# The fourth layer's attention: order of the row work, the rotation and the image copy on VectorE and GpSimd

### Which function is being tuned?

```python
q = x @ Wq.T
k, v = jnp.split(x @ Wkv.T, 2, axis=-1)        # 16 images, 256 tokens, 8 heads x 16
q = q * cos + rotate_half(q) * sin
k = k * cos + rotate_half(k) * sin
dots = jnp.einsum('bhid,bhjd->bhij', q, k) * scale
dots = jnp.einsum('bhij,gh->bgij', dots, Wpre)
attn = jax.nn.softmax(dots, axis=-1)
attn = jnp.einsum('bhij,gh->bgij', attn, Wpost)
out = jnp.einsum('bhij,bhjd->bhid', attn, v)
t = t + out @ Wo.T + bo
...
gates = jnp.einsum('bhnd,hde->bhne', _ln_t(t), gate_w)
```

### What does the change do?

On GpSimd the copy of the next image (`l3_h`) becomes the first thing of a step with `s % 4 == 0`, and `row_rs` and `row_keep` go from the start of each step to its end. On VectorE the reciprocal goes behind the maximum, the rotation goes from before the maximum to behind the maximum and the row logits, the row statistics go one step later (from `at[8]` to `at[9]`, before the copy of the mixed tile), and the row normalisation one step later (from `at[9]` to `at[10]`). TensorE's and ScalarE's programs stay as they are.

```diff
 # GpSimd
             def l3_step(*at):
                 cur, prev = at[:2]
-                row_rs(1, row_tile(at[9]))
-                row_keep(1, row_tile(at[10]))
+                if cur is not None and cur[1] % 4 == 0:
+                    b = 2 * cur[0] + cur[1] // 4
+                    if not isinstance(b, int) or b + 1 < B:
+                        if cur[1] == 4:
+                            pool.wait_ge(ln["aTs"], LN_END["aTs"] + cur[0] + 2)
+                        l3_h(b + 1, 1 - cur[1] // 4)
                 if prev is not None:
...
-                    if s % 4 == 0 and more:
-                        if s == 4:
-                            pool.wait_ge(ln["aTs"], LN_END["aTs"] + k + 2)
-                        l3_h(b + 1, 1 - s // 4)
                     if s % 4 == 2 and more:
                         l3_rope(b + 1, 1 - s // 4)
                     if s % 4 >= 2 and more:
                         l3_qx(b + 1, 1 - s // 4, s % 4 - 2)
+                row_rs(1, row_tile(at[9]))
+                row_keep(1, row_tile(at[10]))
 # VectorE
+                if cur is not None:
+                    k, s = cur
+                    m, u, b = 8 * k + s, s % 2, 2 * k + s // 4
+                    more = not isinstance(b, int) or b + 1 < B
+                    dve.wait_ge(l3["sc"], L2_END["sc"] + m + 1)
+                    dve.tensor_reduce(mx3[:, u, :], ps[:, 2 * u:2 * u + 2, :].rearrange("p a (h k) -> p (a h) k", k=HW), AX.X,
+                                      ALU.max, negate=True).then_inc(l3["mx"], 1)
                 if prev is not None:
                     m, u = 8 * prev[0] + prev[1], prev[1] % 2
                     dve.wait_ge(l3["exp"], L2_END["exp"] + 4 * m + 4)
                     dve.reciprocal(rc3[:, u, :], sm3[:, u, :]).then_inc(l3["rc"], 1)
-                if cur is not None:
-                    k, s = cur
-                    m, u, b = 8 * k + s, s % 2, 2 * k + s // 4
-                    more = not isinstance(b, int) or b + 1 < B
-                    if more and s % 4 == 1:
-                        l3_rotary(b + 1)
-                    dve.wait_ge(l3["sc"], L2_END["sc"] + m + 1)
-                    dve.tensor_reduce(mx3[:, u, :], ps[:, 2 * u:2 * u + 2, :].rearrange("p a (h k) -> p (a h) k", k=HW), AX.X,
-                                      ALU.max, negate=True).then_inc(l3["mx"], 1)
                 row_logits(1, row_tile(at[11]))
+                if cur is not None and s % 4 == 1 and more:
+                    l3_rotary(b + 1)
+                if row_tile(at[9]) is not None:
+                    row_stats(1, row_tile(at[9]), l3["t4"])
                 if prev2 is not None:
...
                     row_total(tile8, ps[:, 7, 0:C], tt, l3["t4"])
-                    row_stats(1, tile8, l3["t4"])
-                row_norm(1, row_tile(at[9]))
+                row_norm(1, row_tile(at[10]))
```

### What does the profiler show before the change?

How to read it: one execution, slowest core, us unless ns; L and a number is a source line. 1 busy time by engine, 2 the same in 40 slices (tenths; PEclk the granted TensorE clock), 3 DMA queues, 4 the chain that set the end, 5 groups by cost and what they waited for, 6 DMA issues and landing times. The chain is left out here.

```text
span 1164.0 us, 22912 instructions
## 1 busy us (share of the span) xinstructions
PE 855.8 (74%) x7336; PEld 657.0 (56%) x7336; DVE 727.9 (63%) x1638; ACT 625.5 (54%) x1933; POOL 551.9 (47%) x596
## 2 busy tenths in 40 slices
PE   4778876995899999984005653689999899999417
PEld 2555555773566666663003443478777777777313
DVE  6999983774577777774941000467676676665675
ACT  4899984773687777781002221365555655555100
POOL 4888881556122222221015886465656656654101
PEclk9999997996899999997557776799999999999557
DMA  8600000000000000003102334400000000000202
GB/s 273 170 0 0 0 2 1 1 1 1 1 1 2 0 0 0 0 2 90 55 10 62 53 55 64 108 1 1 2 1 0 0 0 0 1 1 1 73 1 77
DMA packets 44355, 32.32 MB, mean 28 GB/s; under 512 B 2950, under 2 KB 41126, under 8 KB 44294
## 3 DMA queue, kind: packets, MB, share of 16 engines
q1 hardware_dynamic: 38407, 27.10, 8.0%
q0 software_dynamic: 5888, 4.46, 2.8%
HBM read 18.56 MB, written 12.86 MB: 27 GB/s over the span
## 5 line engine op out<-in xcount | busy, mean ns | idle before, releaser
L994 ACT ACTIVATE arena<-ps,arena 128x256 f32<-128x256 f32 x256 | 117.9, 473 | 34.2 <-DVE arena L1490 20.2
L1991 PEld LDWEIGHTS ps<-arena 128*128 128x128 f32 x1024 | 120.7, 192 | 14.7 <-issue 9.9
L1991 PE MATMUL ps<-arena 128*128 128x128 f32 x1024 | 127.9, 278 | 0.3 <-POOL arena L684 0.3
L1964 PE MATMUL ps<-arena,wdn 128*128 128x256 f32 x512 | 123.0, 384 | 3.7 <-POOL wdn L665 3.0
L916 ACT ACTIVATE arena<-ps,arena 128x256 f32<-128x256 f32 x256 | 118.3, 486 | 4.0 <-DVE arena L1274 3.5
L573 POOL TENSOR_TENSOR rrs<-rve,work 128x1 f32<-128x1 f32 x64 | 35.2, 550 | 147.4 <-DVE rve L1234 147.4
L1964 PEld LDWEIGHTS ps<-arena,wdn 128*128 128x128 f32 x512 | 94.6, 193 | 15.4 <-POOL wdn L665 3.5
L1274 DVE TENSOR_REDUCE arena<-ps 128x4 f32<-128x1024 f32 x64 | 78.1, 1222 | 17.5 <-PE ps L1828 17.1
L1490 DVE TENSOR_REDUCE arena<-ps 128x4 f32<-128x1024 f32 x64 | 77.6, 1212 | 14.3 <-PE ps L1964 14.1
L985 ACT ACTIVATE wdn<-ps 128x512 f32<-128x512 f32 x64 | 38.2, 597 | 85.4 <-PE ps L1991 85.4
L684 POOL TENSOR_TENSOR arena<-wpost,arena 128x512 f32<-128x512 f32 x64 | 66.6, 1041 | 31.6 <-DVE arena L1482 31.3
(11 more groups left out here) (304 smaller groups left out, 2228.5 us busy)
## 6 DMA issues: line engine op xcount, KB each, us to landing
rows_d<-big SPq DMA_DIRECT2D x2, 2048.0 KB, 8.7
big<-sums_d SPq DMA_DIRECT2D x4, 768.0 KB, 9.2
big<-in_x SPq DMA_DIRECT2D x4, 512.0 KB, 8.4
sums_d<-wdn SPq DMA_DIRECT2D x1, 2048.0 KB, 10.6
sums_d<-tt SPq DMA_DIRECT2D x1, 2048.0 KB, 15.5
out<-wdn SPq DMA_DIRECT2D x8, 256.0 KB, 2.1
arena<-in_wup SPq DMA_DIRECT2D x8, 170.5 KB, 2.3
wdn<-in_wdn SPq DMA_DIRECT2D x1, 1360.0 KB
```

The source lines that it names most:

```text
L994: act.activation(p3[:, u, h, :], ps[:, 2 * u + h // 2, (h % 2) * HW:(h % 2 + 1) * HW], ACT.Exp, bias=mx3[:, u, h:h + 1], accum_out=sm3[:, ...
L1964: ins = pe.matmul(ps[:, 2 * u + t // 2, (t % 2) * HW:(t % 2 + 1) * HW], qx3[:, bu, 4 * c4 + t, :, :].rearrange("p h q -> p (h q)"), qk3[:, ...
L1991: pe.matmul(ps[:, 4 + kt, t * P:(t + 1) * P], p3[:, pc % 2, t, kt * P:kt * P + P], mix3[:, pc % 2, t, :], start=True, stop=True).then_inc( ...
```

### What were the times without the change?

| | before |
|---|---|
| time, median of 3 | 1171.25 us |
| the profiled execution | 1166.13 us, span 1164.0 us |
| PE busy over the span | 855.8 us (74%) |
| DVE busy | 727.9 us (63%) |
| ACT busy | 625.5 us (54%) |
| POOL busy | 551.9 us (47%) |
| 850 to 900 us: PE, DVE, ACT, POOL busy | 46.05, 35.44, 28.43, 29.66 us of 50 |
| 900 to 950 us: PE, DVE, ACT, POOL busy | 46.36, 33.07, 28.41, 31.22 us of 50 |
| granted TensorE clock, 760 to 1050 us | 1.00 |

### What happened to the run time?

The edit cost 1.1% of the run time.

The changed kernel takes 1183.09 us, the median of 4 runs (1179.87 to 1189.12), against 1171.24 us for the kernel before: 1.0107 times as long, with a 95% interval of 1.0081 to 1.0134. Measured a second time, beside each other, the two took 1184.54 and 1171.55 us (1.0111, 1.0046 to 1.0176). The execution that was profiled first is the longest of the changed kernel, 1189.12 us with a span of 1187.0 us, so its stages are compared rather than its span.

A forecast was written before the change was run, and what follows sets the result against it. The prediction took TensorE to bound the stage and summed a new stall of 16.5 us, less 10 us for the early copy and 3.4 us for ScalarE's L863, to +3 us: 1174.5 us, range 1166 to 1181 us.

The forecast's parts named there:

- TensorE bounds the stage: In the fourth layer's attention stage TensorE was said to be busy for 46 of 50 us, idle mostly in three places.
- A new stall of 1.1 us for each of 15 images, 16.5 us: Before output product L2004, TensorE would wait about 1.1 us per image for the shuffle, now behind the maximum; cost 16.5 us.
- this chain: VectorE's work behind the scores: maximum 1.21, reciprocal 0.1, cosine product 0.62, shuffle 0.73 us; 2.66 us, with signal some 2.7.
- The early copy gains 10 us: Before projection L1927, GpSimd's earlier image copy would leave only the logits' wait: 0.65 us for each of 15 images, about 10.
- the wait before the value projection (0.38 us): TensorE's wait before L1934, where only the logits' way through VectorE holds it: about 0.38 us, expected to remain before L1927.
- The 3.4 us for ScalarE's copy come back: TensorE's 3.4 us wait for ScalarE's L863 would go, as the maximum no longer stands behind the rotation and exponentials come earlier.
- The later row statistics and norm take nothing from TensorE: Moving VectorE's row statistics and norm later was claimed to cost TensorE nothing, with the total of VectorE's work unchanged.
- The sum of +3 us: Net forecast change for the kernel: stall 16.5 us, less 10 us for the copy and 3.4 us for L863.
- The direction: The whole kernel was forecast to become slower: chance 0.53, against 0.25 for faster and 0.22 for within 0.2%.
- The rival that the time came from elsewhere, the clock above all: Experiments' rival: time comes from the clock and stretches outside the stage, not the order of work; no chance given.

### Why was the prediction right or wrong?

The main cause of the measured 11.9 us is the rotation's move behind the maximum. TensorE's output product may not overwrite PSUM bank 7 before the rotation's shuffle has read it. Before, the shuffle ran in VectorE's idle time while TensorE made the scores; now it can only start when the scores have ended and the maximum is through, and TensorE stands still in front of the output product in 13 images. With the rotation's cosine product and shuffle alone moved back ahead of the maximum, and everything else as changed, the kernel took 1165.5 us, beside 1184.5 us for the changed kernel measured with it, and the interval ahead of the output product fell by 13.6 us, all that it had grown.

The Trainium skill (PSUM — Partial Sum Buffer, section "PSUM bank collisions raise a hardware error") says that accesses of different engines to PSUM should be guarded by bank and group of partitions, not by address. This kernel has such a guard between shuffle and product, and the trace of the changed kernel shows what it costs: a wait of 11.4 us in 13 times. No run here shows what would happen without it.

Point by point, where the loop is the time from the first to the last scores of the stage and the drain is what follows, up to the first column sum behind the stage:

- **TensorE bounds the stage.** Right. In the 322.3 us of the loop before the change TensorE was idle for 25.4 us (322.30 - 296.87), and the loop's 8.5 us of loss are the sum of the changes between the starts of its groups of matmuls.
- **A new stall of 1.1 us for each of 15 images, 16.5 us.** Right in mechanism and near in size for one image, too large in number. The interval ahead of the output product grew by 1.0 to 1.1 us in 13 images, 13.5 us in all, because the first two rotations have no output product in their step; the interval behind it grew by 1.2 us. In one step of the changed kernel the product starts 2.63 us behind the scores' end where it was 1.62 us. The reciprocal, put at 0.1 us in this chain, hardly shows: the cosine product starts 0.01 us behind the end of the maximum.
- **The early copy gains 10 us.** The size was off. The intervals ahead of the projection of the next image shrank by 8.2 us in the changed kernel. I had priced what remains by the wait before the value projection (0.38 us); before the query and key projection 5.4 us in 8 times remained, 0.68 us each, and 1.2 us in 4 times. Nor does the gain reach the time by itself: with the copy alone moved, the loop shortened by only 3.0 us, since TensorE came earlier to its next wait, for ScalarE's copy of the normalised channels, which grew from 3.4 to 7.1 us.
- **The 3.4 us for ScalarE's copy come back.** Right for the rotation's move alone, which took 3.3 us off the intervals ahead of the value product, where that copy is waited for. In the changed kernel the same intervals shrank by only 0.5 us: beside the early copy TensorE comes to them sooner, and once it waits 1.3 us for VectorE's late copy of the mixed tile.
- **The later row statistics and norm take nothing from TensorE.** This is the step that failed. The norm now ends one step later, right where TensorE's row transpose asks for it, and behind the late rotation it misses: that interval grew by 3.9 us, and the profile now lists 2.4 us of waiting for the norm, in 7 times. Both moves have a part in it: undoing the row work took 1.9 us off, undoing the rotation 2.7 us. And behind the last scores, where there is no other work to hide it, the chain of total, statistics, norm and transpose got longer: the drain grew from 25.5 to 29.8 us. The prediction did not price the drain at all. With the row work alone undone, loop and drain of the changed kernel fell by 1.9 and 3.7 us, and the kernel took 1177.8 us instead of 1183.1 us.

In the loop the later row work is a loss only behind the late rotation. The changed kernel with only the rotation back in its old place has a loop 5.5 us shorter than the kernel with the early copy alone, and takes 1164.2 us against 1168.8 us measured beside it, where single runs of the two overlap (1161.9 to 1168.1 and 1162.4 to 1172.1 us). It has the later row work, and the reciprocal behind the maximum, whose move the prediction priced only as a part of the new chain; which of the two gives the 5.5 us was not separated.

The last row tile of the drain shows how the drain got longer. In the changed kernel, its total L1222, the logits L1258 of the tile before, its statistics L1231 and its row transpose on TensorE:

```profile
1104.37 0.29 DVE L1222 TENSOR_TENSOR tt<-ps,tt 128x128 f32<-128x128 f32 x1 [0.19 <-PE ps L2007]
...
1106.73 0.17 DVE L1258 TENSOR_SCALAR sk<-ps 128x8 f32<-128x8 f32 x1 [1.55 <-PE ps L1780]
1106.85 0.29 DVE L1231 BATCH_NORM_STATS2 rst<-tt 128x6 f32<-128x128 f32 x1
...
1108.77 0.44 PE L1774 MATMUL ps<-const,ra 128*128 128x128 f32 x1 [2.08 <-DVE ra L1247]
```

and before, its total, statistics and row transpose:

```profile
1084.07 0.29 DVE L1220 TENSOR_TENSOR tt<-ps,tt 128x128 f32<-128x128 f32 x1 [0.53 <-PE ps L2004]
...
1084.50 0.29 DVE L1229 BATCH_NORM_STATS2 rst<-tt 128x6 f32<-128x128 f32 x1
...
1086.45 0.45 PE L1771 MATMUL ps<-const,ra 128*128 128x128 f32 x1 [0.60 <-DVE ra L1245]
```

The statistics used to follow the total after 0.43 us; now they stand behind the logits of the tile before and follow after 2.48 us, and the transpose comes 4.40 us behind the total instead of 2.38 us. The other row transposes of the drain wait up to 1.1 us where they waited 0.4 to 0.8 us, since the norm now stands between the total and them.

The sum of +3 us was thus built of a stall 1.8 us too large, gains of the copy and of ScalarE's copy 1.8 and 2.9 us too large, and nothing for the row transpose, which came 3.9 us later in the loop, and for the drain, which took 4.2 us more. The smaller intervals gave back 1.4 us, and what follows the drain took 0.7 us more. The direction held; the time lay above the range.

The rival that the time came from elsewhere, the clock above all, explains only why the first profile shows 23 us. It does not explain the medians: loop and drain were 12.7 us longer in that profile and 12.7 us in the second one ((330.76 + 29.78) - (322.30 + 25.52)), at a granted clock of 1.00 through the loop in both. In the drain the clock was lower in the changed kernel, 0.79 against 0.87, but the drain's length goes with the row work and not with the clock: 29.3 us at 0.85 with the rotation put back alone, 26.0 us at 0.82 with the row work put back alone.

### What carries over to other kernels?

An operation that frees a buffer belongs in the time in which its engine waits anyway. Ahead of the maximum VectorE had 1.36 us idle in a step of the changed kernel, and the readers of the bank needed about as much; moved behind it, they cost the bounding engine 14.7 us, and with those two readers moved back the kernel was 19.1 us faster. A helper can be split by which memory its parts hold, the readers of the shared PSUM bank early and the one that reads SBUF late; here moving the whole rotation back did as well in time (0.992 of the kernel before, against 0.9956 for the split).

When work goes one step later in a software pipeline, price two more things than the steady step: the consumer that stood just behind it, and the drain, where the chain lies open. And a gain at one wait can feed the next wait of the same engine, as with the early copy alone, where 4.8 of 8.1 us were given back; look at what that next wait hangs on. And price two moves of one engine together: behind the late rotation the later row work lost 1.9 us in the loop.

### What did the runs show of the hardware?

In the profiled execution of the changed kernel TensorE's clock stayed at half speed for longer in the third layer, in code that the change doesn't touch. The stretch from 301 to 321 us, before:

```profile
301.00:321.00 20.00, 18.76 (x157) 13.53 (x158) 13.53 (x22) 18.49 (x71) 3.29 (x5) 1.00 0.00 1
```

and changed:

```profile
301.00:321.00 20.00, 17.81 (x73) 12.89 (x72) 9.14 (x15) 13.47 (x49) 2.43 (x4) 0.57 0.00 1
```

TensorE is busy for 18.76 and 17.81 us, but at a granted clock of 1.00 (2.4 GHz) it does 157 matmuls and at 0.57, mostly at 1.2 GHz, only 73; from 280 to 300 us, where it did only 38 and 37 matmuls, the granted clock was 0.50 in both. The Trainium skill (TensorE: Matmul & The Clock Gate, "Part 1: The HAM clock gate") says that how many matmuls run slow at a kernel's start differs from run to run of one kernel. The traces show the same in the middle of a kernel: in a second profile of the changed kernel, with the same instructions, TensorE did 114 matmuls from 301 to 321 us at a granted clock of 0.72, and the first scores came at 745.76 us instead of 750.73 us. On other executions the kernel before itself ranged from 1166.0 to 1176.5 us, where its first three runs lay between 1171.22 and 1171.36 us, so whole times carry some us that the loop, which repeats to 0.1 us in the two profiles of the changed kernel, does not.

A wait took longer in the rolled loop than in the unrolled steps of the changed kernel. The query and key projection started after waits of 5.4 us in 8 times (0.68 us each) inside the loop, and in four of the unrolled steps after 0.3 us each:

```profile
PE ps L1930 <- DVE sk L1258: 5.4, 8, 0.8
PE ps L1930 <- issue: 1.2, 4, 0.3
```

From the end of VectorE's logits to the start of the projection it took 0.33 us in a step of the loop (831.88 to 832.21 us) and 0.10 us in an unrolled one (810.03 to 810.13 us). In the loop the numbers waited for are computed in registers; that this is the reason was not tested.
